# Two plain MLPs: where the second products and the transposes of TensorE wait

## The edit

The wait for the five gelu tiles of a group ahead of `fc2` becomes a wait for four; the wait for the fifth goes ahead of the first matmul that reads it, in the first sequence. The wait for all eight writes of `hn` and `hn_st` ahead of the transposes becomes one wait for each sequence's two writes, and the transposes of `hn` and `hn_st` alternate. Numbers and sizes of the matmuls and transposes stay.

```diff
@@ -1458,12 +1458,14 @@
                                     nc.tensor.matmul(dst, w_st[l][:, c], hi[:, u, 1, :], start=False, stop=True).then_inc(S["fc1_mm"], 1)
 
                             def fc2(e):
-                                pe.wait_ge(S["gelu_done"], (n * experts + e + 1) * MT)
+                                pe.wait_ge(S["gelu_done"], (n * experts + e + 1) * MT - 1)
                                 if not isinstance(n, int) or n or e:
                                     pe.wait_ge(S["upd_done"], (n * experts + e) * 2)
                                 for s in range(G):
                                     for m in range(MT):
                                         k = P if m < MT - 1 else HL + 1
+                                        if s == 0 and m == MT - 1:
+                                            pe.wait_ge(S["gelu_done"], (n * experts + e + 1) * MT)
                                         wt = w_main[l][:, off2 + (e * 4 + m) * D:off2 + (e * 4 + m + 1) * D] if m < MT - 1 else w_last[l][:, e * D:(e + 1) * D]
                                         mm = nc.tensor.matmul(b_fc2[s // 2][:, (s % 2) * D:(s % 2 + 1) * D], hid[0:k, e % 2 if experts > 1 else u, m, s * T:(s + 1) * T], wt,
                                                               start=(m == 0), stop=(m == MT - 1))
@@ -1472,14 +1474,13 @@
 
                             def transposes():
 
-                                pe.wait_ge(S["hn_done"], n * 2 * G + 6 * G)
                                 if front:
                                     pe.wait_ge(S["h_done"], n * 2 * G + 4 * G)
                                 for s in range(G):
-                                    nc.tensor.transpose(b_h0[:, s * T:(s + 1) * T], hn[:, s, 0:P], ident[:, :])
-                                for s in range(G):
                                     if s == 0 and l == 2 and front:
                                         pe.wait_ge(S["lg_done"], n + 2)
+                                    pe.wait_ge(S["hn_done"], n * 2 * G + 4 * G + 2 * s + 2)
+                                    nc.tensor.transpose(b_h0[:, s * T:(s + 1) * T], hn[:, s, 0:P], ident[:, :])
                                     mm = nc.tensor.transpose(b_h1[:, s * T:(s + 1) * T], hn_st[:, s, :, :].rearrange("p c f -> p (c f)"), ident[:, :])
                                 mm.then_inc(S["h_mm"], 1)
```

## The program it belongs to

```python
# block 1 (layer norm, exact gelu)
x = x + gate_mlp[:, None, :] * _mlp(_modulate(_layernorm(x), shift_mlp, scale_mlp), fc1_w, fc1_b, fc2_w, fc2_b)
# block 2 (rms norm, gelu in its tanh form)
h2 = modulate(rmsnorm(x, g2, D), scale_mlp, shift_mlp)
m = jax.nn.gelu(h2 @ fc1_w.T + fc1_b, approximate=True) @ fc2_w.T + fc2_b
x = x + gate_mlp[:, None, :] * m
```

## The kernel as it stood

| what | value |
|---|---|
| time before, median of 3 runs | 1643.5 us (1642.75 to 1643.67) |
| the profiled execution's own time | 1642.23 us |
| its span | 1640.4 us |
| PE busy over the span | 1370.2 us (84%) |
| first plain MLP, 505 to 598 us | PE busy 83.83 of 93.00 us, granted clock 0.99 |
| second plain MLP, 917 to 1008 us | PE busy 84.70 of 91.00 us, granted clock 0.99 |
| PE idle ahead of `fc2` (L1468), both MLPs | 10.9 us, ended by the gelu (L1545) |
| the same by the line's own view | 29.5 us in 32 waits, weight loads and matmuls together |

### Its profile

One profiled execution on the slowest core, in us unless ns is written; L12 is line 12 of the kernel. 1 busy time (PEld: TensorE's weight loads), 2 busy tenths in 40 slices (PEclk: granted clock), 3 DMA queues, 4 the chain that ended last, 5 costly groups with the idle time before them and its releaser, 6 DMA issues. The chain is left out here.

```text
span 1640.4 us, 37835 instructions
## 1 busy us (share of the span) xinstructions
PE 1370.2 (84%) x13177; PEld 1077.3 (66%) x13177; DVE 1119.8 (68%) x3181; ACT 768.6 (47%) x1751; POOL 651.2 (40%) x1001
## 2 busy tenths in 40 slices
PE   6797688778857956888886795799998799999998
PEld 3675367667646844666665684577776588887777
DVE  5786799999956855998986675588887633233222
ACT  2364122222213316988895231698987333333331
POOL 0255244444432316777773231344453322222220
PEclk9988899998988975999999798699999799999999
DMA  3701111111111000000000100100000000000000
GB/s 118 242 2 56 65 16 17 16 18 16 16 34 41 0 32 28 2 1 0 0 2 2 58 0 13 47 2 0 0 1 3 1 8 8 1 6 8 8 8 15
DMA packets 88367, 37.37 MB, mean 23 GB/s; under 512 B 71215, under 2 KB 84595, under 8 KB 87223
## 3 DMA queue, kind: packets, MB, share of 16 engines
q1 hardware_dynamic: 87334, 33.51, 7.9%
q10 hardware_dynamic: 930, 2.50, 0.4%
HBM read 30.65 MB, written 5.35 MB: 22 GB/s over the span
## 5 line engine op out<-in xcount | busy, mean ns | idle before, releaser
L1316 DVE TENSOR_REDUCE a_rmax<-bank 128x8 f32<-128x1024 f32 x128 | 156.5, 1223 | 27.6 <-PE bank L1090 24.6
L807 POOL TENSOR_TENSOR h_pv_prod<-h_pv_prod,h_v 128x1728 f32<-128x1728 f32 x32 | 111.4, 3480 | 158.1 <-ACT h_pv_prod L874 158.1
L843 PE MATMUL bank<-h_pv_prod,ident 128*128 128x160 f32 x1024 | 151.6, 308 | 2.4 <-POOL h_pv_prod L807 2.4
L843 PEld LDWEIGHTS bank<-h_pv_prod,ident 128*128 128x128 f32 x1024 | 146.6, 197 | 4.4 <-DVE h_out L952 1.8
L1797 PE MATMUL bank<-w_main,m_hid 128*128 128x144 f32 x1024 | 146.8, 298 | 0.0
L1843 ACT ACTIVATE m_hid<-bank 128x512 f32<-128x512 f32 x144 | 85.5, 598 | 124.7 <-PE bank L1782 124.6
L1196 ACT ACTIVATE a_pt<-bank 128x512 f32<-128x512 f32 x256 | 136.5, 582 | 7.3 <-PE bank L1101 6.2
L1797 PEld LDWEIGHTS bank<-w_main,m_hid 128*128 128x128 f32 x1024 | 132.9, 195 | 9.7 <-issue 0.8
L1903 DVE SCALAR_TENSOR_TENSOR m_upd<-bank,m_wts,m_upd 128x144 f32<-128x144 f32 x96 | 30.8, 363 | 133.4 <-PE bank L1797 133.4
L1545 ACT ACTIVATE m_hid<-bank 128x512 f32<-128x512 f32 (+1 forms) x80 | 47.7, 597 | 110.6 <-PE bank L1458 110.5
L1297 POOL TENSOR_TENSOR a_stack<-a_rest,a_stack 128x144 bf16<-128x144 f32 x128 | 57.3, 471 | 95.9 <-ACT a_stack L1247 95.9
(11 more groups left out here) (390 smaller groups left out, 3878.4 us busy)
## 6 DMA issues: line engine op xcount, KB each, us to landing
gate_all<-gates_dram SPq DMA_DIRECT2D x6, 2304.0 KB, 8.5
x_all<-in_x SPq DMA_DIRECT2D x1, 2304.0 KB, 9.6
turned<-h_out SPq DMA_DIRECT2D x32, 72.0 KB, 5.4
h_y<-turned SPq DMA_DIRECT2D x32, 72.0 KB, 1.9
out<-x_all SPq DMA_DIRECT2D x8, 288.0 KB, 2.5
gate_all<-in_skew SPq DMA_DIRECT2D x1, 2048.0 KB
x_all<-in_ada SPq DMA_DIRECT2D x1, 1296.0 KB
w_main<-in_main ACTq DMA_DIRECT2D x1, 1226.0 KB
```

The costliest lines, as they stand in the source:

```text
L807: return eng.tensor_tensor(pv_prod[:, u, k, :, 0:DH], pv_prod[:, u, k, :, DH].unsqueeze(3).to_broadcast([P, n, H, DH]), vv[:, u, k.start * ...
L843: mm = nc.tensor.matmul(b_sum[w][:, 0:H * (DH + 1)], ident[:, :], pv_prod[:, w, k, :, :].rearrange("p h d -> p (h d)"), start=(k == 0), st ...
L1316: nc.vector.tensor_reduce(rmax[:, 8 * half:8 * half + 8].rearrange("p (j c) -> p c j", c=2), s_pair, AX.X, ALU.max).then_inc(S["max_done"], 1)
```

## On the chip

Faster: a run takes 0.97% less time than it did.

The changed kernel took 1627.2 us (median of 4 runs, 1625.92 to 1629.46) against 1643.6 us before: ratio 0.9903, 95% interval 0.9886 to 0.992, which is 16.4 us less. The profiled execution took 1627.51 us, its span is 1625.7 us.

A forecast was written before the change was run, and what follows sets the result against it. The prediction took TensorE to bound the kernel in the plain MLPs; 7.9 us from the second products plus 4 us from the transposes made 11.9 us less than 1643.6 us, so 1631.6 us, forecast as 1632 us, range 1628 to 1637 us.

The forecast's parts named there:

- The place: Plain MLPs' steady groups: TensorE bounds them at about 11.4 us, idle only 0.68 us ahead of the second products.
- The step that failed: Second products, first sequence: four matmuls at 0.123 us fill 0.49 us of the gap, 7.9 us in 16 groups.
- The ceiling: Gap ahead of the second products: at most 16 times 0.68 us, 10.9 us, can be gained.
- Slack behind the gap: After the second products: GpSimd's last part is ready 2.2 us before its first reader, so the gain isn't taken back.
- The filling: Fill steps before first products: earlier transposes gain some 1.1 and about 1 us, taken as 2 us per MLP, 4 together.
- The strongest way to the slower side: TensorE in 16 groups: split waits drain its queue, five more 0.10 us restarts each, adding 8 us; slower by over 0.2%: 0.02.

## Looking back

### Why the prediction was wrong in its size

It forecast 1632 us, in a range of 1628 to 1637 us, and the time was 1627.2 us, 0.8 us below the range. The direction and the mechanism held; one term of the sum had half its size.

- **The place.** It said that TensorE bounds the two plain MLPs and that its one idle time in a steady group is the wait of the second products (`fc2`) for the gelu of the fifth tile, 0.68 us in 16 groups. That held: without it the group shrank from 11.37 us to 10.46 us, with 0.23 us of the difference unseen by the idle time (below).
- **The step that failed: the length of the four matmuls that fill the gap.** It divided 1.23 us by "ten such matmuls" and took 0.123 us each, 0.49 us for four, and let the fifth tile's matmul still wait. But each of these float32 matmuls leaves two records in the profile: 640 records for 320 matmuls. So the ten were five, and the four that fill the gap take 0.98 us. In the changed kernel the second products start at 550.64 us, the fifth tile's gelu ends at 551.43 us and its matmul comes at 551.64 us, 0.21 us later, and waits for nothing. The whole stall goes, not 0.49 us of it. Measured: 0.91 us in a steady group, 14.6 us if all 16 are taken alike, where the prediction had 7.9 us. **This is the main cause of the outcome: with the split second products alone the kernel took 1626.9 and 1628.2 us in two sets of runs, and the two MLPs together took 14.9 us less in the mean of its two profiles.** When the fifth tile's product was put third, so that only two products, 0.49 us, stood ahead of it, its start came 0.35 us late and the group grew by 0.42 us; those two products fill as much time as the prediction gave to four.
- **The ceiling was too low as well.** It took 16 x 0.68 = 10.9 us from the idle time between matmul records. A record of the first products lasts 0.40 us while the next starts after 0.23 us, so idle time between records leaves out part of the stall. The last two matmuls of the first products in the kernel before:

```profile
554.54 0.40 PE L1457 MATMUL bank<-m_lo,w_hi 128*64 128x512 f32 x1
...
554.77 0.40 PE L1458 MATMUL bank<-m_hi,w_st 128*64 128x512 f32 x1
```

  The second products began at 555.85 us, 1.08 us behind the last of them, where 0.23 us would do: 0.85 us. The first sequence then took 1.33 us before the change and 1.25 us with it, another 0.08 us. That is the 0.91 us that was gained, within rounding. The whole 10.9 us beside its 4 us for the transposes would have given 1628.6 us, still 1.4 us above what was measured.
- **Slack behind the gap.** It said that nothing gives the gain back, as GpSimd's part is ready 2.2 us early. That held; 1.3 us of it are left.
- **The filling, the two steps ahead of an MLP's first products.** It put 4 us on the transposes in the two MLPs, part of it lost to the lower clock. The two MLPs took 203.8 and 202.9 us with both parts and 205.9 and 207.2 us with the second products alone, which gives 3.2 us in the mean and 2.1 to 4.3 us by pairs, so 4 us isn't ruled out. Two misses met in it. The first product comes 2.7 us earlier in each MLP, where the prediction's 1.1 and 1 us make 2.1 us; and it took almost nothing off for the lower clock, where about half of the 2.7 us is lost if the clock rises at the same moment. In two profiles with the split second products it rose 17.0 and 17.1 us into the second MLP; with the transposes' part that MLP took 101.8 us, without it 103.3 us, 1.5 us apart. That its 2 us a MLP came near is in part luck.
- **The strongest way to the slower side.** It feared that more waits drain TensorE's queue at 0.10 us each. With only the transposes' wait split by sequence, the steady group stayed at 11.37 us: these waits, already met, cost nothing that can be seen.

The terms as measured, 14.6 + 3.2 = 17.8 us, agree with the time that the two MLPs took together, 221.4 us before and 203.4 us in the mean of two profiles. The median fell by 16.4 us in one set of runs and by 17.1 us in the other. The difference lies within what the stages that the change leaves alone do from one profile to the next: together they took 1417.9 to 1424.1 us, with the same code.

The Trainium skill, "Perfetto Trace Analysis", section Engine Utilization, halves TensorE's output rate for FP32_LOW_HIGH. If that is the mode of these matmuls, an estimate from its figure of 307.2 G elements a second is 128 x 144 / 307.2 G x 2 = 0.12 us for one float32 matmul of this size. The trace has two records 0.123 us apart from start to start, 0.246 us in all, so here they differ and the measurement decides.

### What to carry to other kernels

Before a duration is divided by the count in a row, compare that count with the number of instructions that the program issues: each float32 matmul of the second products left two records, so "x8" was four matmuls. Size a stall on TensorE by the starts of its matmuls, not by the idle time between records that overlap. When a consumer waits for several tiles, let it start on those that are ready, and ask one thing only: does the work ahead of the last tile (here 0.98 us) last longer than what is left of its producer (here 0.79 us from the start of the second products)? If so the whole stall goes; if not, what is left of it stays and a restart with it (with 0.49 us ahead, the group lost 0.42 us).

### What the runs showed of the hardware

TensorE's clock rose from 1.2 to 2.4 GHz (granted clock 0.50 to 0.99) at very different times for the same instructions. In two profiles of one kernel, the split second products alone, the first fast product of the first MLP came 15.0 and 18.0 us after VectorE's first instruction of that MLP. In fourteen passes through the filling (two MLPs in seven profiles, with either order of the transposes) it came after 14.3 to 18.0 us. Kernels with the same instructions up to that point differ too: 17.0 and 17.0 us in one profile of the whole change, 14.7 and 14.3 us with the transposes alone. A product of 512 columns comes every 0.43 us at the lower level and every 0.23 us at the upper one. So an earlier start during filling is worth about half of its 2.7 us when the clock rises at the same moment (101.8 against 103.3 us), and looks like more in a run whose clock rises early (2.3 and 2.7 us with the transposes alone). The Trainium skill, "TensorE: Matmul & The Clock Gate", section "What's actually happening", says that the moment of the rise isn't tied to the kernel's start and varies from run to run for the same kernel; these traces agree, with 15.0 and 18.0 us for one kernel.

Where the other few microseconds between profiles come from (the stretch ahead of the first MLP ended at 487.1 to 492.4 us, the attention between the two took 301.7 to 304.0 us) wasn't settled; these traces show only that they lie in stages that no kernel here changed.
